# Two pairs of score banks for the causal attention of a decoder's second layer

## The diff under test

Scores alternate between banks 0, 1 and banks 4, 5 (`M_PAIRS`), so that the scores of unit u wait for the clip of unit u-2. The values of half a batch row (four units) are collected in bank 7 alone, and ScalarE copies that bank four times a group, after the units 5, 9, 13 and at the end, instead of twice two banks; the values of units 4, 8 and 12 wait for the copy before. The copies of batch row 1 go to two other tiles (`tq`, `lat`). `to_tokens`, `project` and `out` of batch row 0 move from the units 11 to 13 to the group's end, where they alternate with those of batch row 1, and use the score banks, now free. Since these banks are also those of the next group's prelude, its first matmul waits for the last addition to x (`x_attn`), and not, as before, the product with the rotated queries later on. The wait at the end of `dve_combine` moves to just before the statistics that read x.

```
-        m_on = (flat(ke_bd[:, :, :]), flat(kdn[:, :, :]))
+        m_on = ((flat(ke_bd[:, :, :]), flat(kdn[:, :, :])), (tq, lat))
...
+        M_PAIRS = ((0, 1), (4, 5))
...
             if q:
-                pe.wait_ge(S("ms_read"), MX * q)
+                pe.wait_ge(S("x_attn"), QB * (QUADS + q))
             warm(pe, 0, 2)
             pe_ln(pe, "a", QUADS + q, q, 0)
...
             pe.wait_ge(S("lat"), q + 1)
-            pe.wait_ge(S("x_attn"), QB * (QUADS + q))
...
-                else:
-                    pe.wait_ge(S("ms_read"), MX * q + u)
+                elif u >= 2:
+                    pe.wait_ge(S("ms_read"), MX * q + u - 1)
...
-                        i = pe.matmul(bank(jj)[:, to], ka[r:r + STRIP, g, b * T + lo:b * T + lo + P],
+                        i = pe.matmul(bank(M_PAIRS[u % 2][jj])[:, to], ka[r:r + STRIP, g, b * T + lo:b * T + lo + P],
...
             def values(u):
-                if u == MU:
-                    pe.wait_ge(S("mo"), 4 * q + 2)
+                if u % 4 == 0:
+                    pe.wait_ge(S("mo"), 4 * q + u // 4)
...
-                        o = bank(4 + g // 2, STRIP, STRIP * k)[:, g % 2 * T + kt * P:(g % 2 + 1) * T]
+                        o = bank(7, STRIP, STRIP * k)[:, g % 2 * T + kt * P:(g % 2 + 1) * T]
...
             def to_tokens(b):
-                if b == 1:
-                    pe.wait_ge(S("x_attn"), QB * (QUADS + q) + 1)
+                pe.wait_ge(S("ms_read"), MX * (q + 1) - 1)
                 pe.wait_ge(S("mo"), 4 * q + 2 * b + 2)
...
             def project(b):
+                pe.wait_ge(S("ms_read"), MX * (q + 1))
                 pe.wait_ge(S("mon"), QB * q + b + 1)
...
-                if u >= MU + 3 and u < MU + 6:
-                    yield u_at(q, u) + 1.7
-                    (to_tokens, project, out)[u - MU - 3](0)
-            for k, step in enumerate((to_tokens, project, out)):
-                yield u_at(q, MX + 2) + 1.5 + 2 * k
-                step(1)
+                if u == MX:
+                    yield u_at(q, u) + 1
+                    to_tokens(0)
+            yield u_at(q, MX + 2) + 0.3
+            project(0)
+            yield u_at(q, MX + 2) + 1.5
+            to_tokens(1)
+            yield u_at(q, MX + 2) + 2.5
+            out(0)
+            yield u_at(q, MX + 2) + 3.5
+            project(1)
+            yield u_at(q, MX + 2) + 5.5
+            out(1)
...
-            def copy_values(b):
-                a.wait_ge(S("mpv"), (MX * q + MU * (b + 1)) // 2)
-                if b == 1:
-                    a.wait_ge(S("m_tokens"), QB * q + 1)
-                for c in range(2):
-                    a.activation(m_on[c], bank(4 + c), ACT.Copy).then_inc(S("mo"), 1)
+            def copy_values(half):
+                a.wait_ge(S("mpv"), MX // 2 * q + 2 * (half + 1))
+                a.activation(m_on[half // 2][half % 2], bank(7), ACT.Copy).then_inc(S("mo"), 1)
...
-                if u == MU + 1:
+                if u % 4 == 1 and u > 1:
                     yield u_at(q, u) + 2.2
-                    copy_values(0)
+                    copy_values(u // 4 - 1)
...
             yield at(-6)
+            v.wait_ge(S("x_next"), q + 1)
             dve_ln_stats(v, "a", QUADS + q, q)
...
-                v.scalar_tensor_tensor(out[:, :, 0:3 * P], ps[:, 0:2, 0:3 * P], -CLIP,
+                v.scalar_tensor_tensor(out[:, :, 0:3 * P], ps[:, 4 * (u % 2):4 * (u % 2) + 2, 0:3 * P], -CLIP,
...
-                if u == MU + 3:
-                    yield u_at(q, u) + 2.3
-                    tokens(0)
-                if u == MU + 5:
-                    yield u_at(q, u) + 2.3
-                    added(0)
+            yield u_at(q, MX) + 2
+            tokens(0)
             yield u_at(q, MX + 2) + 2.5
             tokens(1)
+            yield u_at(q, MX + 2) + 4
+            added(0)
             yield u_at(q, MX + 2) + 6.5
             added(1)
...
             v.tensor_tensor(xb, y, xb, ALU.add).then_inc(S("x_next"), 1)
-            v.wait_ge(S("x_next"), q + layer * QUADS + 1)
```

More of the change, by code:

```diff
@@ L1237, in to_tokens @@
                     for g in range(MG):
-                        i = pe.matmul(bank(7)[:, t * M_COLS:(t + 1) * M_COLS],
-                                      m_on[g // 2][:, g % 2 * T + t * P:g % 2 * T + (t + 1) * P],
+                        i = pe.matmul(bank(b)[:, t * M_COLS:(t + 1) * M_COLS],
+                                      m_on[b][g // 2][:, g % 2 * T + t * P:g % 2 * T + (t + 1) * P],
                                       C("m_sel")[:, g * M_COLS:(g + 1) * M_COLS], start=(g == 0),
@@ L1244, in project @@
             def project(b):
+                pe.wait_ge(S("ms_read"), MX * (q + 1))
                 pe.wait_ge(S("mon"), QB * q + b + 1)
                 for t in range(2):
-                    i = pe.transpose(bank(7)[:, t * P:(t + 1) * P], m_out[:, 2 * b + t, :], ident)
+                    i = pe.transpose(bank(M_PAIRS[1][b])[:, t * P:(t + 1) * P], m_out[:, 2 * b + t, :], ident)
                 i.then_inc(S("moT_ps"), 1)
@@ L1253, in out @@
                     j = 2 * b + t
-                    i = pe.matmul(bank(7)[:, t * P:(t + 1) * P], m_oT[:, j * P:(j + 1) * P], W("m_o"),
+                    i = pe.matmul(bank(b)[:, t * P:(t + 1) * P], m_oT[:, j * P:(j + 1) * P], W("m_o"),
                                   start=True, stop=True)
@@ L1283, in act_mla @@
                          ACT.Copy).then_inc(S("mva"), 1)
-            def copy_values(b):
-                a.wait_ge(S("mpv"), (MX * q + MU * (b + 1)) // 2)
-                if b == 1:
-                    a.wait_ge(S("m_tokens"), QB * q + 1)
-                for c in range(2):
-                    a.activation(m_on[c], bank(4 + c), ACT.Copy).then_inc(S("mo"), 1)
+            def copy_values(half):
+                a.wait_ge(S("mpv"), MX // 2 * q + 2 * (half + 1))
+                a.activation(m_on[half // 2][half % 2], bank(7), ACT.Copy).then_inc(S("mo"), 1)
             def turned(b):
                 a.wait_ge(S("moT_ps"), QB * q + b + 1)
-                a.activation(m_oT[:, b * T:(b + 1) * T], bank(7)[:, 0:T], ACT.Copy).then_inc(S("moT"), 1)
+                a.activation(m_oT[:, b * T:(b + 1) * T], bank(M_PAIRS[1][b])[:, 0:T], ACT.Copy).then_inc(S("moT"), 1)
             for u in range(MX):
@@ L1302, in act_mla @@
                 a.activation(view[0], view[1], ACT.Exp, scale=float(MD + MR) ** -0.5).then_inc(S("mp"), 1)
-                if u == MU + 1:
+                if u % 4 == 1 and u > 1:
                     yield u_at(q, u) + 2.2
-                    copy_values(0)
-                if u == MU + 4:
-                    yield u_at(q, u) + 2.2
-                    turned(0)
+                    copy_values(u // 4 - 1)
             yield u_at(q, MX + 1) + 2
-            copy_values(1)
-            yield u_at(q, MX + 2) + 4
+            copy_values(3)
+            yield u_at(q, MX + 2) + 1.4
+            turned(0)
+            yield u_at(q, MX + 2) + 4.4
             turned(1)
@@ L1339, in tokens @@
                 v.wait_ge(S("m_tokens"), QB * q + b + 1)
-                o = bank(7)[:, 0:2 * M_COLS].rearrange("p (t c) -> p t c", t=2)
+                o = bank(b)[:, 0:2 * M_COLS].rearrange("p (t c) -> p t c", t=2)
                 v.reciprocal(m_rden[:, t, :], o[:, :, D:M_COLS]).then_inc(S("mden"), 1)
@@ L1349, in added @@
                 xb = x_all[:, q * QT + 2 * b:q * QT + 2 * b + 2, :]
-                v.tensor_tensor(xb, xb, bank(7)[:, 0:T].rearrange("p (a d) -> p a d", a=2), ALU.add)                 .then_inc(S("x_attn"), 1)
+                v.tensor_tensor(xb, xb, bank(b)[:, 0:T].rearrange("p (a d) -> p a d", a=2), ALU.add)                 .then_inc(S("x_attn"), 1)
             for u in range(MX):
```

## The computation

```
Q = concat(Qc, Qr); K = concat(Kc, Kr)            # 8 + 4 columns a head, Qr and Kr rotated
scores = clip(einsum('bhqd,bhkd->bhqk', Q, K), -80, 80)
scores = where(tril, scores, -inf)
attn = einsum('bhqk,bhkd->bhqd', softmax(scores / sqrt(12)), V)
x = x + attn.reshape(B, S, 128) @ W_O
```

## Where the time went without the edit

| what | us |
|---|---|
| median of 3 runs | 1032.96 (1032.05 to 1033.17) |
| the profiled execution | 1037.44 |
| its span, first to last instruction | 1035.7 |
| PE busy | 795.4 (77%) |
| VectorE busy | 414.5 (40%) |
| ScalarE busy | 300.8 (29%) |
| causal attention of layer 1 | four groups, 497.5 to 846.9 of the span |

### Profiler output for the unedited kernel

The page is one execution under the profiler, slowest core; times in us unless marked ns, Lnnn a source line. Parts: engine busy times, 40 slices in busy tenths (PEclk is TensorE's granted clock), DMA queues, the critical chain, the costliest instruction groups (busy, mean ns, idle before and its releaser), DMA issues.

```text
span 1035.7 us, 13345 instructions
## 1 busy us (share of the span) xinstructions
PE 795.4 (77%) x5074; PEld 488.3 (47%) x5075; DVE 414.5 (40%) x1056; ACT 300.8 (29%) x547; POOL 125.2 (12%) x146
## 2 busy tenths in 40 slices
PE   0578989888888569880787989899898979737870
PEld 0344565554554435550345456555645553425650
DVE  0355456567353442221134543654554452330102
ACT  0313423323303123330132134214412420305550
POOL 2121011212111010004100000101000100110006
PEclk9989999999898879995687957996997795668995
DMA  9300000000021011115000000100100010001112
GB/s 364 130 1 22 2 21 2 12 22 1 12 83 52 1 36 35 41 54 200 10 1 1 1 1 2 42 1 12 43 0 2 11 42 0 11 11 46 41 35 81
DMA packets 21298, 38.42 MB, mean 37 GB/s; under 512 B 2368, under 2 KB 14784, under 8 KB 20224
## 3 DMA queue, kind: packets, MB, share of 16 engines
q1 hardware_dynamic: 18768, 27.23, 7.7%
q10 hardware_dynamic: 432, 6.29, 1.6%
q0 software_dynamic: 2048, 4.20, 1.4%
HBM read 29.58 MB, written 7.86 MB: 36 GB/s over the span
## 4 chain that ended last, share of the span: by engine, by line
PE 67%; DVE 13%; issue 8%; ACT 6%; DMA 4%; POOL 1%; SPq 0%; ACTq 0%; another core or an unknown queue 0%; DVEq 0%; POOLq 0%
PE ps L274 7%; PE ps L818 7%; PE ps L831 5%; PE ps L1213 5%; PE ps L1498 5%; PE ps L1479 4%; DVE neg_max L1059 3%; PE ps L864 3%; PE ps L1228 3%; DMA sorted_x<-zeros 2%; PE ps L1482 2%; PE ps L874 2%; DVE am L1358 2%; PE ps L1238 2%; PE ps L1183 2%
## 5 line engine op out<-in xcount | busy, mean ns | idle before, releaser
L1059 DVE TENSOR_REDUCE neg_max<-ps 128x4 f32<-128x1024 f32 x64 | 78.4, 1226 | 97.7 <-PE ps L818 97.5
L274 PE MATMUL ps<-cst 128*128 128x512 f32 x158 | 91.5, 700 | 3.5 <-DVE neg_max L1059 2.7
L1358 DVE SCALAR_TENSOR_TENSOR am<-ps,cst 128x768 f32<-128x768 f32 x64 | 61.2, 956 | 81.9 <-PE ps L1213 76.3
L1213 PE MATMUL ps<-qa,ka 32*128 32x256 f32 (+1 forms) x512 | 75.9, 426 | 10.2 <-DVE am L1358 9.6
L1302 ACT ACTIVATE w<-am 128x768 f32<-128x768 f32 x64 | 53.8, 841 | 84.8 <-DVE am L1358 69.7
L1213 PEld LDWEIGHTS ps<-qa,ka 32*128 32x128 f32 x512 | 57.4, 238 | 37.8 <-DVE am L1358 20.7
L279 PE MATMUL ps<-cst,xn_all 128*128 128x128 f32 x80 | 16.4, 314 | 58.0 <-issue 33.2
L1414 POOL DMA_INDIRECT sorted_x<-xn_all,pos x32 | 32.5, 1015 | 212.6 <-DVE pos L386 205.2
L831 PE MATMUL ps<-qs,gla_own 32*128 32x256 f32 x256 | 49.3, 534 | 8.9 <-DVE neg_max L1059 5.3
L1498 PE MATMUL ps<-w,pT 128*128 x384 | 48.8, 279 | 8.6 <-ACT pT L1545 6.6
L1421 POOL DMA_INDIRECT xn_all<-sorted_y,pos x32 | 30.9, 965 | 198.0 <-DMA sorted_y<-pT 188.8
(11 more groups left out here) (245 smaller groups left out, 1302.4 us busy)
## 6 DMA issues: line engine op xcount, KB each, us to landing
w<-in_w ACTq DMA_DIRECT2D x3, 2048.0 KB, 7.9
w<-in_w SPq DMA_DIRECT2D x1, 4096.0 KB, 21.3
pT<-sorted_x SPq DMA_DIRECT2D x12, 256.0 KB, 2.7
sorted_y<-pT SPq DMA_DIRECT2D x24, 128.0 KB, 1.8
ctxT<-in_ctxT SPq DMA_DIRECT2D x4, 512.0 KB, 4.3
gla_own<-in_keys SPq DMA_DIRECT2D x4, 512.0 KB, 4.2
qe_bd<-in_values SPq DMA_DIRECT2D x4, 512.0 KB, 3.9
sorted_x<-zeros SPq DMA_DIRECT2D x1, 1536.0 KB, 24.7
```

Source lines behind the costliest of these rows:

```text
L274: pe.matmul(bank(b), ident, cst[:, 0:QN], start=True, stop=True)
L1059: v.tensor_reduce(neg_max[:, 2 * b:2 * b + 2, h0:h0 + 2].rearrange("p t j -> p j t"), ps[:, p:p + 2, :].rearrange("p j (t k) -> p j t k", ...
L1213: i = pe.matmul(bank(jj)[:, to], ka[r:r + STRIP, g, b * T + lo:b * T + lo + P], qa[r:r + STRIP, g, b * T + lo:(b + 1) * T], start=True, st ...
L1358: v.scalar_tensor_tensor(out[:, :, 0:3 * P], ps[:, 0:2, 0:3 * P], -CLIP, C("clip_mask").unsqueeze(1).broadcast_to([P, 2, 3 * P]), ALU.max, ...
```

## Expected

Scores waiting for the clip bound group 0; PE's own work and the cross-attention bound the others. Gains 15.5 + 4.0 + 2.3 = 21.8 us put the profiled 1037.44 at 1015.6; that execution stood 4.5 above the median, so 1011, range 996 to 1025.

## Timing with the edit

The kernel now needs 2.7% less time.

The changed kernel takes 1006.25 us (median of four) where the kernel before took 1032.51 us in the same job: a ratio of 0.9732, 95% interval 0.9706 to 0.9757 (the two medians divide to 0.9746). The forecast was 1011 us, 996 to 1025.

The account below looks back on a forecast made before the run.

Parts of the forecast that it names:

- the turn of scores and clip: Group 0: scores and clip strictly alternate, 2.05 us a unit; two bank pairs make it 1.35, nearly half of 15.5 gained.
- the loop that takes the turn's place: Group 0: values, scores, two clips, exp, ScalarE's copy, next values; 5.4 us for four units, 1.35 a unit.
- L1213 waits, some 4 us in all: Groups 1 to 3: the scores' waits for the clip, 1.1 to 1.7 us each, removed; bounds 0 and 8.
- every wait reappears there: Groups 1 to 3: lower bound 0 of the gain, all removed clip waits returning at the cross-attention's one pair of banks.
- The moved end: Groups 1 to 3: batch row 0's end leaves the middle, saving 2.67 us, costing 2.1 (1.6 in group 3); 2.3 gained in all.
- The new wait: Group boundary: the next group's first matmul waits for the last addition to x, 0.5 us.
- pushed back 0.4: Group boundary, VectorE: added(0) delays the next group's statistics by 0.4 us, covered by warm-up matmuls started 0.5 later.
- The fallen clock in group 0: Rival: the clock falls in group 0 all the same, leaving a gain of 3.8 or about 9; 1018 to 1023 us; chance 0.25.
- the second pair buys nothing: Rival: another turn takes its place, two units still take 4.1 us; 1031 us, no change; chance 0.06.
- The slower rival: To-tokens, moved to the end, cannot lift the clock mid-group; it stays low to the group's end; 1053 us; chance 0.06.
- The early return of the clock: Rival: denser units shorten low-clock time in groups 1 to 3, by 7 us (1004) or 19 (992); chance 0.13.
- a move of more than 0.05: Sign of being wrong: clock shares of groups 1 to 3 moving by more than 0.05.

Follow-up runs that it names:

- e1: Changed kernel with the second pair undone: all scores in banks 0 and 1, each unit waiting for the clip of the unit before; 1031.15 us.
- e3: Kernel before, with scores alternating between two bank pairs in group 0 alone, values, copies and ends as before; 1021.60 us.
- e4: Kernel before, one bank pair, with a warm-up matmul ahead of every unit of group 0 instead of the first six alone; 1027.79 us.
- e6: Changed kernel without the five warm-up matmuls ahead of units 1 to 5 of group 0; 998.49 us.
- f3: The changed kernel run again, nothing altered; 1005.02 us.
- e2: Changed kernel with two pairs of score banks in group 0 alone, groups 1 to 3 using banks 0 and 1; 1014.83 us.
- e5: Changed kernel with the next group's warm-up and normalisation transposes in bank 7, the wait for the last addition moved to the product to the latents; 1002.45 us.
- f1: Changed kernel with one warm-up matmul in each of three holes where PE waits for the cross-attention's maxima, beside groups 1 to 3; 987.18 us.

## Looking back

### Why the prediction was right, and where it was not

**The direction, the place and most of the size.** It put 15.5 of 21.8 us into group 0, for the turn of scores and clip; measured there 15.9. It named the loop that takes the turn's place, through ScalarE's copy, at 5.4 us for four units; it is 5.13, with a second exponential where the prediction had a second clip. It took the clock to stay up there: 1.00. e1 and e3 show that the pair does this, by taking it away and by adding it alone.

**How the turn and the clock share it.** The prediction wrote nearly half to the turn and the rest to the clock. The rates of e1 bear that out: from one pair at the lower clock to two pairs, two units go from 5.80 to 2.57 us, of which 1.53 is the turn (4.10 to 2.57) and 1.70 the clock. No run has the clock up with one pair for the whole group at no cost: held up by other matmuls it gives 0.5 us (e4), while the denser units keep it up by themselves (e3, e6).

**Groups 1 to 3: the number was near, the reason was not.** Forecast were 6.3 us, 1 to 3 a group; the table has 3.9, 0.8 and 4.0, together 8.7, and 10.9 in f3. The term "L1213 waits, some 4 us in all" went from the list, but as much came back at the cross-attention's maxima: in group 1, before and after, then in groups 2 and 3, where the earlier trace rows had 2.0 each,

```profile
PE ps L831 <- DVE neg_max L1059: 1.3, 1, 1.3
...
PE ps L831 <- DVE neg_max L1059: 2.7, 2, 1.3
...
PE ps L831 <- DVE neg_max L1059: 3.3, 3, 1.3
```

1.4 + 1.3 + 1.3 = 4.0 us. By the prediction's own lower bound ("every wait reappears there") the term was then worth nothing; yet taking the pair away from these groups costs 8.6 us, up to 1.5 of it that run's own (e2). The step that failed is to read the waits of a line as all that its dependency costs. PE's list counts idle time alone; scores that wait while another stage's matmuls run show none, and those matmuls could have had company (0.86 us at the place under e2).

**The moved end.** Forecast at 2.3 us for three groups; e1, which has the smaller value bank too, is 2.5 below the kernel before, in an interval that holds 0 as well. Not settled by the runs.

**The new wait.** Priced at 0.5 us a group: its hole is 0.51 to 0.61 us. But it is not the wait's price, since without it (e5) the transposes come no earlier: the statistics on VectorE, and behind them the power that POOL takes (L269), end at the same time. What the prediction called covered, the statistics "pushed back 0.4", was the equal partner.

**The rivals.** The fallen clock in group 0 did not come; nothing like "the second pair buys nothing" did either. For that rival the Trainium skill was cited, TensorE: Matmul & The Clock Gate, section HAM oscillation, whose kernel gained nothing further from PSUM double-buffering. This case does not agree with it in group 0, 50.7 us with one pair and 34.0 with two. The slower rival's mechanism was seen, in e1, with a clock of 0.69 for 0.81, but not in the changed kernel. The early return of the clock came by itself in one group of one profile (group 1 of f3, 0.86 for 0.72, 4.9 us less than in the other profile), so a move of more than 0.05, a sign that the prediction named for being wrong, did show there. In all three groups f1 has it, for 18 us, inside the 7 to 19 that the prediction had.

### What to carry to other kernels

When one engine fills a buffer and another empties it in strict turn, count a second buffer by the loop that is next (here the copy of the values), not by the idle time alone: that gives both the gain and the next edit. Waits that end while the engine has other work are not in a list of idle times; look in the order of time for stages that could start together and don't. Before spending matmuls on holding the clock up, look for holes that nothing else fills: there three matmuls a group gave 18 us (f1); ahead of every unit, where the values had part of the holes, they cost as much as they gave (e4).

### What was not expected of the hardware

A matmul in each of three holes of 1.33 us, in some 55 us of work, moved the granted clock of the groups from between 0.70 and 0.86 (two profiles) to between 0.93 and 1.00 (one profile), though PE was busy for 43 to 51 of 51 to 57 us without them. And group 0 without its warm-ups stayed at 1.00 with PE busy for 19.9 of 23.0 us (e6), a share of 0.86, where the groups that fell had 0.85 to 0.90. The busy share alone does not tell them apart here.
